# First normalisation of a two-layer transformer kernel taken tile by tile, its input in five transfers, three weights staged elsewhere

## What was changed

The first normalisation now goes through the routine that the other three use (`add_and_norm` on VectorE, `columns_hi` on ScalarE, `transpose` on TensorE, one `power` of GpSimd for each pair of tiles). The input comes in five transfers, the query weight's load is put between them. ScalarE issues four constants and SyncE the other eleven. The stage buffers of three weights move from `big` to `work`. The query weight is split in the middle of the normalisation. The other three weights get their high half in the query loop (ScalarE) and their low half from GpSimd in two instructions (scale, subtract) instead of one of VectorE. The first context is split in the query loop. Some small VectorE work is put behind the query loop.

```diff
+XT = 3
+WQ_AT = 2
+SPLIT_AT = ((0, 1), (0, 3), (1, 2), (1, 0))
...
-        stage = [big[:, i * KC * D:(i + 1) * KC * D].rearrange("p (k n) -> p k n", k=KC) for i in range(4)]
+        stage = [v[:, at:at + KC * D].rearrange("p (k n) -> p k n", k=KC)
+                 for v, at in ((big, 0), (work, shared_end), (work, kf_at + KC * CW), (work, kv_at))]
...
+        def ln_bank(n, t):
+            return (2 if n else 6) + t % 2
...
# SyncE
-            for n, (t0, t1) in enumerate(((0, half), (half, TT - 1))):
-                sp.dma_start(x[:, t0:t1, :], ...).then_inc(x_loaded[n], 16)
+            load_x(0)
+            load_x(XT)
+            load_stage(0)
+            for t0 in range(2 * XT, TT - 1, XT):
+                load_x(t0)
             sp.wait_ge(phase, 1)
-            sp.dma_start(x[0:LAST, TT - 1, :], a["x"][(TT - 1) * P:T, :]).then_inc(x_loaded[1], 16)
-            for n in range(4):
-                sp.dma_start(stage[n], a["w_attn0"][n]).then_inc(stage_full[n], 16)
+            sp.dma_start(x[0:LAST, TT - 1, :], a["x"][(TT - 1) * P:T, :]).then_inc(x_loaded[-1], 16)
+            for n, w in enumerate(("wkf", "wqf")):
+                for j in range(4):
+                    sp.dma_start(bd_f[n][HD * j:HD * (j + 1), FD * j:FD * (j + 1)], a[w]).then_inc(bd_loaded, 16)
+            load_stage(1)
             sp.dma_start(ctx_f, a["ctxT"][0]).then_inc(ctx_loaded, 16)
+            load_stage(2)
+            load_stage(3)
             sp.dma_start(mask_u8, a["mask_b"][0]).then_inc(mask_loaded, 16)
+            for dst, src in CONSTS:
+                sp.dma_start(dst, src).then_inc(const_loaded, 16)
...
# GpSimd
-            power(0)
+            def stage_split_low(n, dst):
+                pool.wait_ge(stage_hi, n + 3)
+                nc.gpsimd.tensor_scalar(stage[n], stage[n], WS, None, ALU.mult).then_inc(stage_scaled, 1)
+                pool.wait_ge(stage_scaled, n)
+                nc.gpsimd.tensor_tensor(dst[1][:], stage[n], dst[0][:], ALU.subtract).then_inc(stage_used, 1)
+            for j in range(PAIRS + 1):
+                power(0, j)
+            stage_split_low(1, wk)
+            context(0)
+            stage_split_low(2, wv)
+            stage_split_low(3, wo)
...
# ScalarE
             act.wait_ge(phase, 1)
-            for dst, src in CONSTS:
-                act.dma_start(dst, src).then_inc(const_loaded, 16)
...
-            for n, dst in enumerate((wq, wk, wv, wo)):
-                stage_split_hi(n, dst)
-            act.wait_ge(const_loaded, 16 * N_CONST)
+            for dst, src in FIRST:
+                act.dma_start(dst, src).then_inc(first_loaded, 16)
+            act.wait_ge(first_loaded, 16 * len(FIRST))
             nc.scalar.activation(gate, gate_in, ACT.Tanh).then_inc(gates_ready, 1)
+            columns_hi(0, lambda j: stage_split_hi(0, wq) if j == WQ_AT else None)
+            act.wait_ge(bd_loaded, 16 * 8)
...
-            layernorm_hi(0)
...
                     if c + 1 < NCH:
                         queries(c + 1, m)
+                    for n, dst in enumerate((wk, wv, wo)):
+                        if (c, m) == SPLIT_AT[n]:
+                            stage_split_hi(n + 1, dst)
+                    if (c, m) == SPLIT_AT[3]:
+                        context(0)
...
# VectorE
-            nc.vector.memset(va, WS)
...
-            layernorm()
-            for n, dst in enumerate((wk, wv, wo)):
-                stage_split_low(n + 1, dst)
-            dve.wait_ge(const_loaded, 16 * N_CONST)
...
+            add_and_norm(0, x_here, lambda t: None, queries_low)
+            dve.wait_ge(first_loaded, 16 * len(FIRST))
...
+            dve.wait_ge(stage_used, 3)
+            nc.vector.memset(va, WS)
+            nc.vector.memset(kv32, 0.0)
+            dve.wait_ge(const_loaded, 16 * len(CONSTS))
+            link(nc.vector.tensor_scalar(bias_v[:], bias_v[:], WS, None, ALU.mult))
...
# TensorE
-            pe.wait_ge(const_loaded, 16 * N_CONST)
-            transposes(0)
-            pe.wait_ge(stage_used, 1)
-            pe.wait_ge(phase, 2)
+            pe.wait_ge(first_loaded, 16 * len(FIRST))
...
+            for t in range(TT - 2 * (KC - 1)):
+                transpose(0, t)
+            pe.wait_ge(wq_split, 1)
             for m in range(KC):
                 queries(0, m)
+                for t in range(TT - 2 * (KC - 1) + 2 * m, TT - 2 * (KC - 1) + 2 * m + 2):
+                    transpose(0, t)
...
-            pe.wait_ge(stage_used, 4)
+            pe.wait_ge(stage_used, 3)
             keys(0)
```

More of the change, by code:

```diff
@@ L256, in build @@
         kT = [carve(CT // 2, F16, "p (k s) -> p k s", k=KC) for _ in range(2)]
+        bd_k = [carve(128, F16) for _ in range(2)]
+        bd_q = [carve(128, F16) for _ in range(2)]
+        kf_at = used[0]
         kf = carve(3 * NH * FD, F32, "p (t f) -> p t f", t=3)
         va = carve(3 * NH * VW, F32, "p (t h c) -> p t h c", t=3, h=NH)
+        kv_at = used[0]
         kv32 = carve(NH * VW, F32, "p (a c) -> p a c", a=NPAIR)
         kvb = [carve(NH * VW // 2, F16, "p (a c) -> p a c", a=NPAIR) for _ in range(2)]
-        bd_k = [carve(128, F16) for _ in range(2)]
-        bd_q = [carve(128, F16) for _ in range(2)]
         assert KC * CW <= 3 * NH * FD
@@ L268, in build @@
               .rearrange("p (m t) -> p m t", m=NPAIR) for h in range(2)]
-        stage = [big[:, i * KC * D:(i + 1) * KC * D].rearrange("p (k n) -> p k n", k=KC) for i in range(4)]
-        bd_f = [big[:, 4 * KC * D + 256 * i:4 * KC * D + 256 * (i + 1)] for i in range(2)]
+        stage = [v[:, at:at + KC * D].rearrange("p (k n) -> p k n", k=KC)
+                 for v, at in ((big, 0), (work, shared_end), (work, kf_at + KC * CW), (work, kv_at))]
+        assert kv_at + KC * D <= work_words and kf_at + KC * CW + KC * D <= kv_at and shared_end + KC * D <= kf_at
+        bd_f = [big[:, KC * D + 256 * i:KC * D + 256 * (i + 1)] for i in range(2)]
         used[0] = shared_end + CT
@@ L389, in build @@
         att_hi = Count(sem("att_hi"))
-        x_loaded, const_loaded = [sem(f"x_loaded{i}") for i in range(2)], sem("const_loaded")
+        x_loaded, const_loaded = [sem(f"x_loaded{i}") for i in range((TT + XT - 1) // XT)], sem("const_loaded")
+        first_loaded, bd_loaded = sem("first_loaded"), sem("bd_loaded")
+        wq_split, stage_scaled = sem("wq_split"), sem("stage_scaled")
         stage_full = [sem(f"stage_full{i}") for i in range(4)]
@@ L475, in build @@
         for layer in range(2):
-            plan["ln", 2 * layer] = pair_banks("n", 2 * layer)
+            plan["ln", 2 * layer] = pair_banks("n", (6, 2)[layer])
             plan["q", layer] = banks([(f"q{m}", Q_BANKS[layer][m]) for m in range(KC)]
@@ L563, in seen @@
         def seen(n, j):
-            return (1 if n == 0 else 2 + (PAIRS + 1) * (n - 1) + j)
+            return (PAIRS + 1) * n + j + 1
+        def ln_bank(n, t):
+            return (2 if n else 6) + t % 2
         def in_pairs(eng, body):
@@ L574, in build @@
         block = ctx.enter_context(nc.Block())
-        CONSTS = [(ident[:], a["ident"]), (bq, a["bq"]), (bk, a["bk"]), (gate_in, a["gates"]),
-                  (mask_c[:], a["mask_f"]), (iota[:], a["iota"]), (bias_gu[:], a["bias_gu"]),
+        FIRST = [(ident[:], a["ident"]), (gate_in, a["gates"]), (bq, a["bq"]), (bk, a["bk"])]
+        CONSTS = [(mask_c[:], a["mask_f"]), (iota[:], a["iota"]), (bias_gu[:], a["bias_gu"]),
                   (token[:], a["token"]), (ones16[:], a["ones16"]), (before16[:], a["before16"]),
@@ L580, in build, with load_x, load_stage @@
                   (route_s[0][:, :, 0:E + 1], a["route0"]), (route_s[1][:, :, 0:E], a["route1"])]
-        N_CONST = len(CONSTS) + 2 * 4
         @block.sync
         def _(sp):
-            half = TT // 2
-            for n, (t0, t1) in enumerate(((0, half), (half, TT - 1))):
-                sp.dma_start(x[:, t0:t1, :], a["x"][t0 * P:t1 * P, :].rearrange("(t p) d -> p t d", p=P)).then_inc(x_loaded[n], 16)
-            sp.wait_ge(phase, 1)
-            sp.dma_start(x[0:LAST, TT - 1, :], a["x"][(TT - 1) * P:T, :]).then_inc(x_loaded[1], 16)
-            for n in range(4):
-                sp.dma_start(stage[n], a["w_attn0"][n]).then_inc(stage_full[n], 16)
+            def load_x(t0):
+                t1 = min(t0 + XT, TT - 1)
+                sp.dma_start(x[:, t0:t1, :], a["x"][t0 * P:t1 * P, :].rearrange("(t p) d -> p t d", p=P)).then_inc(x_loaded[t0 // XT], 16)
+            def load_stage(n):
+                sp.dma_start(stage[n], a["w_attn0"][n]).then_inc(stage_full[n], 16)
+            assert (TT - 1) % XT == 0
+            load_x(0)
[3 more added lines that the diff above has]
+                load_x(t0)
+            sp.wait_ge(phase, 1)
+            sp.dma_start(x[0:LAST, TT - 1, :], a["x"][(TT - 1) * P:T, :]).then_inc(x_loaded[-1], 16)
[3 more added lines that the diff above has]
+            load_stage(1)
             sp.dma_start(ctx_f, a["ctxT"][0]).then_inc(ctx_loaded, 16)
+            load_stage(2)
+            load_stage(3)
```

(111 more changed lines are left out.)

5 lines of the change are left out of this document (removed).

## The computation

```python
def _L0_xattn_ref(query, key, value, attention_mask, Wq, bq, Wk, bk, Wv, bv, Wqf, Wkf, Wo, bo):
    q = heads(query, Wq, bq, Sq); k = heads(key, Wk, bk, Sk); v = heads(value, Wv, bv, Sk)
    q_prime = jax.nn.relu(jnp.einsum('bhnd,fd->bhnf', q, Wqf))
    k_prime = jax.nn.relu(jnp.einsum('bhnd,fd->bhnf', k, Wkf)) * attention_mask[:, None, :, None]
    kv = jnp.einsum('bhnf,bhne->bhfe', k_prime, v)
    qkv = jnp.einsum('bhmf,bhfe->bhme', q_prime, kv)
    qk_sum = jnp.einsum('bhmf,bhf->bhm', q_prime, jnp.sum(k_prime, axis=2))[..., None]
    return (qkv / (qk_sum + 1e-08)) ... @ Wo.T + bo
...
x = x + jnp.tanh(g_xattn[0]) * _L0_xattn_ref(_layernorm(x, axis=-1), ctx_2048, ctx_2048, ...)
x = x + jnp.tanh(g_ffn[0]) * _L0_ffn_ref(_layernorm(x, axis=-1), ...)
x = x + jnp.tanh(g_xattn[1]) * _L1_xattn_ref(_layernorm(x, axis=-1), ctx_2048, ctx_2048, ...)
x = x + jnp.tanh(g_ffn[1]) * _L1_ffn_ref(_layernorm(x, axis=-1), ...)
```

## Where the time went without the edit

| | |
|---|---|
| median of three runs | 1769.01 us |
| profiled execution, its own time | 1778.28 us |
| its span | 1776.4 us |
| its mean granted TensorE clock | 0.974 |
| PE / DVE / ACT / POOL busy | 93% / 60% / 40% / 18% |
| PE's share of the chain that ended last | 86% |

### Profiler output for the unedited kernel

How to read it: one execution, slowest core, us unless ns; L and a number is a source line. 1 busy time by engine, 2 the same in 40 slices (tenths; PEclk the granted TensorE clock), 3 DMA queues, 4 the chain that set the end, 5 groups by cost and what they waited for, 6 DMA issues and landing times.

```text
span 1776.4 us, 34600 instructions
## 1 busy us (share of the span) xinstructions
PE 1654.0 (93%) x13867; PEld 1061.6 (60%) x13867; DVE 1069.8 (60%) x1902; ACT 715.9 (40%) x1126; POOL 314.9 (18%) x330
## 2 busy tenths in 40 slices
PE   1979999999799999999999987999988899999999
PEld 0446666666555577876455554555543565787764
DVE  4745555555466587774563644666653667777755
ACT  2331222222143277774222342555541433777631
POOL 0010111111050212112130111111100502212154
PEclk9999999999899999999999997999997999999999
DMA  5011111111122288975222034333201123888734
GB/s 211 1 34 35 35 35 35 35 35 34 42 90 101 97 285 319 318 247 155 77 84 76 18 90 120 90 91 88 75 15 62 67 102 125 313 318 303 251 109 144
DMA packets 86652, 211.48 MB, mean 119 GB/s; under 512 B 17913, under 2 KB 42041, under 8 KB 85497
## 3 DMA queue, kind: packets, MB, share of 16 engines
q1 hardware_dynamic: 62800, 159.73, 27.0%
q0 software_dynamic: 9280, 30.42, 5.5%
q10 hardware_dynamic: 14448, 19.55, 3.1%
HBM read 173.05 MB, written 31.99 MB: 115 GB/s over the span
## 4 chain that ended last, share of the span: by engine, by line
PE 86%; DVE 6%; ACT 3%; issue 2%; ACTq 1%; DMA 1%; SPq 0%; POOL 0%; DVEq 0%
PE psum L1960 55%; PE psum L2197 7%; PE psum L2242 6%; PE psum L2387 4%; PE psum L2083 3%; PE psum L2332 2%; PE psum L2068 2%; PE psum L2371 2%; DVE work L1868 2%; PE psum L2216 1%; PE psum L2094 1%; ACTq L921 1%; PE psum L1973 1%; DVE work L1700 1%; DMA work<-in_ctxT 1%
## 5 line engine op out<-in xcount | busy, mean ns | idle before, releaser
L1960 PE MATMUL psum<-big,work 128*128 128x256 f16 (+3 forms) x2880 | 259.6, 251 | 7.6 <-DVE big L1780 7.4
L1960 PEld LDWEIGHTS psum<-big,work 128*128 128x128 f16 (+1 forms) x2880 | 240.5, 106 | 33.8 <-issue 10.4
L1960 PE MATMUL psum<-nT_hi,work 128*128 128x400 f16 (+1 forms) x1088 | 212.4, 338 | 0.3 <-issue 0.3
L1960 PE MATMUL psum<-wproj,work 128*128 128x512 f16 (+3 forms) x1152 | 163.7, 302 | 5.6 <-DVE wproj L1855 5.6
L1960 PE MATMUL psum<-work,wproj 128*128 128x361 f16 x960 | 159.6, 322 | 6.8 <-issue 5.3
L1960 PEld LDWEIGHTS psum<-nT_hi,work 128*128 128x128 f16 (+1 forms) x1088 | 110.4, 102 | 78.0 <-issue 6.2
L2197 PE MATMUL psum<-work,big 128*128 128x512 f16 (+3 forms) x663 | 149.3, 384 | 5.2 <-DVE x L1747 4.5
L1868 DVE TENSOR_REDUCE work<-psum 100x2 f32<-100x722 f32 x128 | 112.8, 903 | 46.9 <-PE psum L2332 45.7
L1960 PEld LDWEIGHTS psum<-wproj,work 128*128 128x128 f16 (+1 forms) x1152 | 96.7, 110 | 66.9 <-DVE wproj L1855 6.0
L1960 PEld LDWEIGHTS psum<-work,wproj 128*128 128x128 f16 x960 | 93.3, 99 | 65.6 <-issue 7.2
L2242 PE MATMUL psum<-work,big 128*128 128x512 f16 (+1 forms) x576 | 130.9, 379 | 0.0
(11 more groups left out here) (222 smaller groups left out, 2590.7 us busy)
## 6 DMA issues: line engine op xcount, KB each, us to landing
wproj<-in_w_expert SPq DMA_DIRECT2D x40, 704.0 KB, 6.0
work<-in_w_expert SPq DMA_DIRECT2D x40, 704.0 KB, 5.7
work<-in_ctxT SPq DMA_DIRECT2D x32, 722.0 KB, 4.5
wproj<-in_w_expert SPq DMA_DIRECT2D x20, 768.0 KB, 5.6
work<-in_w_expert SPq DMA_DIRECT2D x20, 768.0 KB, 7.0
ys_d<-big ACTq DMA_DIRECT2D x24, 512.0 KB, 6.8
xn_d<-norm SPq DMA_DIRECT2D x26, 256.0 KB, 2.0
big<-in_w_attn SPq DMA_DIRECT2D x6, 1024.0 KB, 13.0
```

The lines of the kernel that those rows point to most:

```text
L1960: ins = nc.tensor.matmul(dst, stationary(sh, k), moving(mh, k), start=n == 0, stop=n == total - 1)
```

## Measured

Change in run time: -1.2%.

The kernel after takes 1750.04 us (median of four runs, 1748.05 to 1753.86), before 1769.05 us (four runs, 1768.25 to 1778.95): a ratio of 0.9879, 95% interval 0.9853 to 0.9905. The profiled execution took 1753.86 us, its span is 1752.0 us, its mean granted clock 0.975. Faster, by 19.0 us of the medians; the forecast was 1745 us, in a range of 1734 to 1757.

The account below looks back on a forecast made before the run. The prediction took TensorE (93% busy) to bound the kernel, though not at the start. Its terms, 22 us for the opening, minus 3 for the query loop, plus 5 at its end, gave 24 us, so 1745 us, range 1734 to 1757.

Parts of the forecast that it names:

- first term: Opening up to the first feature product: from 68.51 us to near 46, 22 us gained.
- order, not data: Start of normalisation: ScalarE issued all constants and scaled four weights (7.31 us) before serving a tile.
- TensorE's opening is on the path: Whole kernel: TensorE is one long chain after its opening, so what leaves the opening comes off the end.
- The start of the tiles: Start of normalisation: four constants landed at 13.3 us; with the tanh, tiles start at 14.
- The end of the opening: Normalisation ends near 42 us, first feature product comes near 46 instead of 68.51: 22 us gained.
- A pair of tiles: Normalisation pipeline: 3.4 us a pair, 24 us in all, against 3.3 us a pair before.
- The split of the query weight: Middle of the normalisation: adds 4 us.
- The query loop: ScalarE scales three weights (1.83 us each) and a context inside the loop: 3 us charged.
- The first keys: End of the query loop: context ready earlier, but 4 us of work moved to VectorE; 5 us come back.
- The way to a slower kernel: GpSimd's low halves hold first keys 25 us or more, tiles at 4.5 us a pair: 1772 us; slower chance 0.03.

## Afterwards

### Why the prediction came out right, with its first term too large

**The main cause.** The opening is shorter because the normalisation starts 20.4 us earlier: the first transpose comes at 13.82 us instead of 34.21. Two things do it. ScalarE's constants and weight scaling no longer stand ahead of the tiles: the old kernel with this reordering alone had its first transpose at 24.67 us, its first feature product 11.2 us earlier, and took 1760.90 us beside 1769.93. And no tile waits for the measurement of the others: with the rest of the change, that brings the start from 24.67 to 13.82. The prediction named only the first as what held the tiles back (order, not data). The pipeline so gained is longer, 36.5 us from the first transpose to the first feature product against 32.6 in the reordered old kernel, so 7.0 of these 10.9 us are kept. With the new pipeline whole but ScalarE again scaling all weights first, the first transpose came at 28.59 us and the kernel took 1771.96 us, 1.0007 of the old one (0.9989 to 1.0025): without the order the pipeline brings nothing that the times show.

**That TensorE's opening is on the path, and that what it gains reaches the end.** Right. At the first key-feature product, behind which both kernels run the same code, 21.25 us were gained; the medians differ by 19.0. With the four first constants issued ahead of the input, the first transpose came 2.03 us earlier and the first feature product 2.01.

**The start of the tiles, forecast at 14 us when the four constants have landed.** 13.82 us. The mechanism was right: ScalarE started when the last of them was there. That the number fits so well is in part luck. The last constant's transfer was taken to be issued at 5.45 us and to last 7.8; it was issued at 4.05 us, since a memset of 1.38 us no longer stood ahead of ScalarE's start, and lasted 8.7.

**The end of the opening, forecast as 22 us earlier.** This is the term that was mis-sized: 18.2 us. Two estimates in it were low. A pair of tiles was put at 3.4 us and took 4.08, because VectorE measures the next pair, works out scales and makes low halves in the same round. One pair took 5.41 us, as its transposes stood behind a query product at the low clock; with the products behind all transposes this pair took 4.08 too. The split of the query weight cost 3.4 us where I had 4. So the normalisation ended at 43.85 us, not 42. Between there and the first feature product I allowed 4 us and it took 6.5. TensorE runs dry for 2.00 us, since the four query products made between the transposes can't be read out before the last small split, and over the next product the granted clock was 0.55, so mostly its lower level (1.2 GHz): it took 3.8 us. In the kernel with VectorE's moved work put behind the first keys, whose code up to there is the same, it took 2.1 us behind the same gap, at full clock. With the four products behind the transposes the gap is gone, and the feature product still comes 2.9 us later.

**The query loop, charged with 3 us for ScalarE's three weights and a context.** Too much: no cost of them can be seen. The feature products follow each other at 2.75 us before and after, so ScalarE had the room. From the first to the end of the last it took 35.85 us before and 36.39 after; the difference is the granted clock of 0.50 over the last twelve matmuls.

**The first keys, 5 us to come back.** 3.6 us came back: from the last query-loop product to the first key-feature product 23.68 us before, 20.07 after. All of it is TensorE's first idle time, 5.30 us before and 1.78 after, since the context is ready in time. What stayed is the low clock behind it (5.24 and 5.19 us for the first 24 products, granted clock 0.73 and 0.74) and the second wait (1.52 and 1.49 us), which has another reason now. Before, ScalarE read the first keys late, because it stood until 113.88 us for the next context's transfer and then split that context, until 115.29 us. After, VectorE's moved work holds their low halves. I had put that work at 4 us; from 88.84 us to the first low half of the keys at 94.55 it was 5.7. The scaling of the value bias took 2.48 us, and 0.42 where the same instruction ran with GpSimd idle: GpSimd was splitting the next context from 89.96 to 92.88 us. The Trainium skill, "SBUF — State Buffer", section "Who interferes with whom", says that VectorE's two-port modes, open to a tensor_scalar, and GpSimd lock one another out for a whole instruction; the trace agrees, with these two numbers. Moving this work behind the keys gave 1.1 us.

**The way to a slower kernel, GpSimd's low halves of three weights late by 25 us.** The mechanism was there and small: the last of them ended at 88.44 us, and TensorE stood 1.78 us for it. Without GpSimd's multiplications by 64 the keys started at 87.12 us, but their second half at 94.98 instead of 95.18, since VectorE's moved work gates it. So this wait is not worth its length.

**The sum.** 18.2 - 0.5 + 3.6 is 21.3 us, against the 24 of the forecast, and the time is 5 us above it and in the range. The opening and the keys were forecast too good, the query loop too bad, and part of this cancels. The remaining 2.3 us between 21.3 and the medians' 19.0 were not isolated. The runs show a source of that size: over the unchanged remainder the profiled executions took 1642.3 to 1648.8 us, longer where more of it ran at the low clock.

### What to carry to other kernels

Where an engine starts late, list what each engine does in program order ahead of its first useful instruction: weight scaling and constant loads that nothing needs yet can hold a whole stage, and a finer pipeline brought nothing to the time here while the weights stood there. Once they are gone, the first transfer that the pipeline waits for sets the stage, one for one. A wait that the trace blames on one engine is worth nothing if another engine's work ends at nearly the same place behind it.

### What the runs showed of the hardware

- TensorE's clock after a short gap differs from run to run. Behind an idle time of 2.00 us at the same point of the program the next twelve matmuls ran with a granted clock of 0.55 in one execution (3.8 us) and of 1.00 in another (2.1 us); the two kernels differ only behind that point. The Trainium skill, "TensorE: Matmul & The Clock Gate", section "What's actually happening", calls the number of matmuls at the low clock at a kernel's start "run-variable" for one and the same kernel. The traces here show the like of it in the middle of a program.
- Over some 1645 us of the same code (13444 matmuls) the profiled executions of eight kernels differ by 6.5 us (1642.3 to 1648.8), longer where more of the time was at the low clock. That is more than most of the single steps studied here.
- GpSimd's fp32 multiplication by a constant, 128x2048, took 5.38 us, longer than its subtraction of the same size with two inputs (4.08 us). ScalarE reads and writes this size in 1.9 us, VectorE makes the scaled difference in one instruction in 2.29 us.
- Two of VectorE's tensor_scalar on four columns, 0.37 us together otherwise, took 3.05 us while GpSimd's subtraction ran.
